# Second and third cross-attention: another order of the projections inside a step, and a later masked key copy

**Profile.** How to read it: one execution, slowest core, us unless ns; L and a number is a source line. 1 busy time by engine, 2 the same in 40 slices (tenths; PEclk the granted TensorE clock), 3 DMA queues, 4 the chain that set the end, 5 groups by cost and what they waited for, 6 DMA issues and landing times. The chain is left out here.

```text
span 2828.1 us, 40494 instructions
## 1 busy us (share of the span) xinstructions
PE 2204.2 (78%) x12940; PEld 1456.0 (51%) x12941; DVE 1253.9 (44%) x3716; ACT 1066.9 (38%) x2765; POOL 1007.7 (36%) x1008
## 2 busy tenths in 40 slices
PE   7999859960999688886999888886602988669797
PEld 5666534530555355564666555554201555458553
DVE  6777556640111366654221555544363000145532
ACT  4666611110333166664222566665100222045232
POOL 6887633323111155553000443444201233128400
PEclk9999979985999899998999999998655999875699
DMA  3110000006111200002000000000022333323101
GB/s 122 48 39 9 1 27 0 0 12 242 50 38 41 83 13 16 16 2 71 7 0 0 23 9 16 9 2 1 32 89 91 82 92 92 73 88 95 38 0 60
DMA packets 82769, 122.05 MB, mean 43 GB/s; under 512 B 12044, under 2 KB 66095, under 8 KB 79024
## 3 DMA queue, kind: packets, MB, share of 16 engines
q1 hardware_dynamic: 72768, 103.06, 11.3%
q0 software_dynamic: 9552, 16.95, 2.7%
q10 hardware_dynamic: 288, 0.00, 0.0%
HBM read 89.42 MB, written 31.48 MB: 43 GB/s over the span
## 5 line engine op out<-in xcount | busy, mean ns | idle before, releaser
L712 ACT ACTIVATE a_p<-a_s_ps,a_negm 128x128 f32<-128x128 f32 x1536 | 443.1, 420 | 199.2 <-DVE a_negm L516 117.7
L419 POOL TENSOR_TENSOR a_fold<-a_p 128x512 f32<-128x512 f32 x192 | 243.9, 1270 | 166.9 <-ACT a_p L712 166.9
L884 PE MATMUL a_w_ps<-c_ident,a_p 128*128 128x128 f32 x1536 | 244.7, 289 | 35.3 <-ACT a_p L712 32.8
L884 PEld LDWEIGHTS a_w_ps<-c_ident,a_p 128*128 128x128 f32 x1536 | 187.9, 148 | 93.5 <-ACT a_p L712 54.1
L162 PE MATMUL f_h_ps<-f_xT,f_w 128*128 128x512 f32 x512 | 225.6, 599 | 9.2 <-ACT f_xT L132 4.8
L665 ACT ACTIVATE a_pT<-a_w_ps 128x512 f32<-128x512 f32 x256 | 161.1, 630 | 95.3 <-PE a_w_ps L884 93.1
L139 ACT ACTIVATE f_h<-f_h_ps,f_b 128x512 f32<-128x512 f32 (+1 forms) x128 | 88.0, 688 | 255.6 <-PE f_h_ps L162 255.6
L516 DVE TENSOR_REDUCE a_negm<-a_s_ps 128x4 f32<-128x512 f32 x256 | 162.3, 677 | 46.5 <-PE a_s_ps L875 46.5
L162 PEld LDWEIGHTS f_h_ps<-f_xT,f_w 128*128 128x128 f32 x512 | 97.8, 193 | 127.0 <-issue 126.6
L520 DVE CUSTOM_DVE_ANT_0 a_s_ps<-a_s_ps,in_sb_rel 128x128 f32<-128x128 f32 x512 | 130.6, 320 | 60.0 <-PE a_s_ps L875 60.0
L1361 DVE SCALAR_TENSOR_TENSOR ro_h<-ro_u_ps,ro_xs,ro_sg 128x512 f32<-128x512 f32 x39 | 29.3, 751 | 244.9 <-PE ro_u_ps L1422 244.9
(11 more groups left out here) (375 smaller groups left out, 4433.9 us busy)
## 6 DMA issues: line engine op xcount, KB each, us to landing
ce_w<-in_f_w SPq DMA_DIRECT2D x16, 1024.0 KB, 8.0
in_sb_cT<-in_ctxT SPq DMA_DIRECT2D x16, 512.0 KB, 4.2
ga_nm<-neg_max_dram SPq DMA_DIRECT2D x64, 128.0 KB, 3.0
slot_rows<-pad SPq DMA_DIRECT2D x13, 387.0 KB, 6.8
ro_xs<-slot_rows SPq DMA_DIRECT2D x39, 129.0 KB, 2.1
rows_dram<-rows SPq DMA_DIRECT2D x4, 1056.0 KB, 12.0
x_sb<-in_x SPq DMA_DIRECT2D x4, 1024.0 KB, 9.3
ro_wg<-in_f_gate SPq DMA_DIRECT2D x1, 4096.0 KB, 13.8
```

The costliest lines, as they stand in the source:

```text
L419: G_.tensor_tensor(fold1[:, two, :, :], p[:, u % 2, two, :, 0:S // 2], p[:, u % 2, two, :, S // 2:S], ALU.add).then_inc(s["fold1"], 1)
L712: e = nc.scalar.activation(p[:, u % 2, i, a, :], s_ps[:, i, a, :], ACT.Exp, scale=(1.0 if rel is None else -1.0), bias=negm[:, u % 2, i, a ...
L884: last = nc.tensor.transpose(bank(u, i)[:, a * P:(a + 1) * P], p[:, u % 2, i, a, :], ident[:, :])
```

**Old kernel.**

| what | value |
|---|---|
| time, median of 3 | 2836.16 us |
| profiled execution, its own time | 2830.27 us |
| its span in the trace | 2828.1 us |
| PE busy | 2204.2 us (78%) |
| VectorE busy | 1253.9 us (44%) |
| ScalarE busy | 1066.9 us (38%) |
| GpSimd busy | 1007.7 us (36%) |
| mean granted TensorE clock | 0.884 |

**Computes.**

```python
x = x + tanh(g_xattn[1]) * _L1_xattn_ref(ctx, ctx, layernorm(x), ...)   # a1
x = x + tanh(g_xattn[2]) * _L2_xattn_ref(layernorm(x), ctx, ctx, mask, ...)   # a2

# a1
v = (value @ Wv + bv); k = (key @ Wk + bk); q = (query @ Wq + bq)      # split into heads
attn = softmax(einsum('bqhd,bkhd->bhqk', q, k) / sqrt(HEAD_DIM))
out = einsum('bhqk,bkhd->bqhd', attn, v) @ Wo + bo
# a2: no biases, but
scores = q k^T / sqrt(D_K) + rel_bias; scores = where(mask, scores, -1e9)
```

**Modification.** The plan of a1 and a2 swaps keys and x in steps 0 and 1 of each four: x is in slot 0, keys in slot 1. Values and queries stay where they were. VectorE's masked key copy moves from before the output scaling (`oT_out`) to behind it and behind norms and statistics, ahead of the residual. ScalarE reads the unit of slot 0 right after the exponents of group 1, ahead of those of group 2 (in a2 also ahead of the copy of transposed probabilities 0).

```diff
-            plan = ((("k0", 0), ("x0", 0)), (("k1", 0), ("x1", 0)), (("v0", 0), ("q0", 0)), (("v1", 0), ("q1", 0)))
+            plan = ((("x0", 0), ("k0", 0)), (("x1", 0), ("k1", 0)), (("v0", 0), ("q0", 0)), (("v1", 0), ("q1", 0)))
...
# VectorE
-                if not rope:
-                    for ch, n in units[0:1]:
+                if behind and not rope:
+                    oT_out(u - 1)
+                if rope:
+                    for ch, n in units[1:2]:
                         work(ch, n)
-                    if behind:
-                        oT_out(u - 1)
-                for ch, n in units[1:2]:
-                    work(ch, n)
                 for t in norms_at(u):
                     norm(t)
...
                     stats(t)
                     means(t)
+                if not rope:
+                    for ch, n in units[1:2]:
+                        work(ch, n)
                 if behind:
                     residual(u - 1)
...
# ScalarE
                 if live:
                     exponents(u, 1)
+                for ch, n in units[0:1]:
+                    work(ch, n)
+                if live:
                     if rel is not None:
                         pT_out(u, 0)
                     exponents(u, 2)
-                for ch, n in units[0:1]:
-                    work(ch, n)
-                if live:
                     if rel is not None:
                         pT_out(u, 1)
```

**Outcome.** Faster: a run takes 3.0% less time than it did.

The changed kernel took 2753.01 us (median of 4 runs, 2748.82 to 2753.61), the kernel before 2835.95 us beside it: a ratio of 0.9703, with a 95% interval of 0.9687 to 0.972.

The account below looks back on a forecast made before the run. TensorE closes a loop between engines, so its slot 1 waits are paid in full. Savings of 38 us in a2 and 16 us in a1 make 54, taken as 50: 2786 us, 8 times in 10 between 2766 and 2812 us.

Parts of the forecast that it names:

- What bounds the steps: In a1 and a2, a loop between engines closed by TensorE, so its waits in slot 1 are paid in full.
- the clock's term: In a2 key steps, most of the output projection's slowdown (1.97 against 1.13 us) comes back, 0.7 us a step.
- value steps without the clock: In value steps, ScalarE reads values one exponent group earlier, saving 1.1 us a step in a2, 0.65 in a1.
- key steps without the clock: In key steps, x's transposes enter slot 0, the key unit fills the wait: 0.9 us saved in a2, 0.5 in a1.
- The masked copy off the chain: In key steps, VectorE's masked key copy has until the next step's slot 0; no size of its own given.
- The rival: In 28 key steps, late ScalarE and VectorE key copies hold back the next step, about 2850 us; chance of slower 0.04.
- the rotary layer: The first attention, claimed to be untouched by the change.

**Why the prediction was wrong in size and right in direction.**

Main cause: ScalarE reads the slot-0 projection out of its PSUM bank one exponent group earlier, so that TensorE, which has to reuse that bank in slot 1, can go on sooner. (An exponent group is four exponentials in a row, 1.21 us; slots 0 and 1 are the places of the two projections in a step.) Moved alone, in the kernel before, this one read gave 2757.25 us against 2838.0 us: 80.8 us, where the whole change gave 82.9 us (2835.95 to 2753.01 us). With it TensorE's wait for values was gone, and its wait for keys in a2 fell from 2.23 to 0.84 us a step.

In a1 and a2 (the second and third attention) 14 steps each make keys and x (key steps) and 14 make values and queries (value steps), in two slots of a step that share a PSUM bank. Keys are read out by ScalarE and then, as the masked copy, by VectorE. A fall is a stretch in which TensorE's granted clock is at about half. TensorE transposes the probabilities in four groups, transposes 0 to 3; the key unit is the projection of the keys, and the swap is the exchange of keys and x between the slots.

What bounds the steps: right. The prediction said that what TensorE waits for in slot 1 is paid in full. The waits for VectorE's key copy (31.2 us in 14 key steps of a2) and for ScalarE's value copy (16.2 us in 12 of its value steps) are gone. Value steps, in which nothing takes the wait's place, are shorter by more than it (1.53 for 1.35 us in a2); in key steps the key unit takes most of its place, as forecast.

The sum, term by term. Measured values are sums of step lengths before less after, for the 14 key and 14 value steps of a layer; the clock's term is what the steps with a fall took beyond the undisturbed length of their kind.

| term | forecast us | measured us |
|---|---|---|
| value steps without the clock, a1 + a2 | 9.1 + 15.4 | 12.4 + 21.4 |
| key steps without the clock | 7.0 + 12.6 | 9.3 + 14.1 |
| clock | 0 + 9.8 | 5.4 + 19.5 |
| sum | 54 (50 taken) | 82.1 |

- The step that failed most is the size of the clock's term, 9.8 us where 24.9 were measured: 15 of the 28 us that the sum lacks. The prediction took one key step's slow output projection (1.97 for 1.13 us), called it 0.7 us per key step of a2 and gave a1 and the value steps nothing. The lengths of all steps could have been read from the same trace: a fall cost 1.3 to 1.7 us, because the half clock, from 1644.5 to 1648 us in that step, slowed transpose 3 and the mask matmuls too, and 14 steps of a2 (10 key, 4 value) and 4 of a1 had one. That idle time in the key steps brings them in a2 is shown from two sides: with useless matmuls in the key steps' wait and nothing else moved, a2 lost its falls in steps 4 to 26 and the kernel got faster (2822.09 against 2833.33 us); with the key steps' wait kept and the value steps' removed, 15 falls stayed in a2, 11 of them in key steps and none in a value step. In a1 the same kernel had falls in 8 key steps and the kernel before in 4, at the same wait in them (25.8 and 25.9 us in all); why, no run shows. The Trainium skill, "TensorE: Matmul & The Clock Gate", section "A second HAM failure mode: psum-queue depth-cycling", tells of a kernel in which cycling through PSUM banks makes TensorE idle briefly between groups and its clock go up and down. This trace agrees: bank waits of 2.23 and 1.35 us, 16 falls in 32 steps.
- Value steps were 9 us too low. The wait in the profile's row was 1.35 us in a2 and 0.8 us in a1; the prediction credited 1.1 and 0.65 us of it without a reason. The query projection of a2 in fact starts 1.53 us earlier in its step (6.82 us behind the scores before, 1655.44 - 1648.62; 5.29 us after): the wait is counted from the modelled end of the matmuls ahead, 0.66 us behind their start, while the next group can start 0.49 us behind it. The a2 step got shorter by 1.53 us, 11.95 to 10.42. With the early read in value steps alone these steps became shorter by the same 33.9 us without the clock; that the kernel's time fell by nearly that, 34.1 us, is luck, as falls went in its value steps (5.4 us) and its key steps took 8.9 us more.
- Key steps were 4 us too low, also by gaps read instead of starts: from the start of transpose 1 to the reciprocals' transposes it took 3.38 us before (1640.25 to 1643.63) and 2.31 us after (1640.57 to 1642.88), 1.07 and not 0.9 us. Their mechanism held only in part as the prediction put it: it credited the swap, by which the 0.65 us of transposes go into slot 0 and the key unit fills the place of the wait. The swap with the late masked copy but without the early read took 2850.77 us, 12.8 us more than the kernel before: the key unit then waits 1.36 us for the copy of x. And with the early read alone the a2 key step was even shorter, 10.11 us, than with all three parts, 10.42: keys in slot 0 are multiplied while TensorE would wait for exponents anyway (0.75 and 0.65 us in the changed kernel's step). In a1 it is the other way round, 9.59 against 9.16 us: VectorE there has two copies of its own to make first, and with the early read alone TensorE still waited 23.2 us for keys, 25.9 us before. So beyond the early read, swap and late copy gain 14 x 0.43 = 6 us in a1 and lose 14 x 0.31 = 4 us in a2 by the medians. Summed over the traced key steps it is 10.6 us gained (2 falls among them) and 2.5 us lost. By these traces, as far as one execution of each kernel tells, the early read gives 73.3 of the 82.1 us of the two layers, and swap and late copy the rest.
- The masked copy off the chain: right, and with keys in slot 1 it is needed. With this copy alone put back ahead of the output scaling, the changed kernel took 2804.82 us, since VectorE then waited 46.4 us in a2 for ScalarE's half.
- The rival, that the two late key copies hold back the next step: it did not come about. VectorE waited 8.3 us in a2 for ScalarE's key copy, 0.33 us in the step looked at, and no wait of TensorE in a2 was put down to either copy. Its figure of about 2850 us does not follow from its terms either: 28 x 0.8 us is 22 us, on top of 2836 us.

Nothing of this touches the first attention, the rotary layer, as forecast: its last score reduction starts at 354.6 us before and at 353.0 us after.

The order of moves that a reader should take from this: the projection behind a wait was not the first thing to move. ScalarE's copy of the keys stood behind an exponent group that started at 1640.51 us and started itself at 1641.51 us, while TensorE had ended the projection at 1639.52 us; with the read moved ahead of that group, VectorE's copy did not wait for it at all. Each engine runs its queue in program order (of ScalarE, VectorE and GpSimd the Trainium skill, "PSUM — Partial Sum Buffer", section "Engine vs sequencer instructions", says the same), so the place of one read in ScalarE's order set when TensorE could go on: in value steps directly, in a2's key steps through VectorE's half, which waited 1.24 us for ScalarE's.

**What to carry to other kernels.**

Where a bank's next writer waits, look in the reader's queue for what stands ahead of the read and doesn't have to: one read moved ahead of one group of exponents was worth 80.8 us. Size such a gain from start to start in the timeline, not by the idle time in the wait rows, and look at the length of every step: two levels of one kind of step (11.49 and 12.8 us) are the clock's doing, and here the slow level went when the waits went. When a change has three parts, price them apart; here one carried nearly all, the other two without it were a loss of 12.8 us, and the late masked copy took away a cost of some 50 us that the swap would have brought.

**What was not expected of the hardware.**

- The granted clock falls to half behind the wait, when TensorE is at work again, not in it (1.00 from 1640 to 1644.5 us with a wait of 2.23 us, 0.53 from 1644.5 to 1648 us).
- The longest single wait does not tell whether the clock falls: in the kernel before, 10 of the 14 key steps of a2 with a wait of 2.23 us had a fall, and 4 of the 14 value steps with one of 1.35 us; with the swap but without the early read all 14 key steps had one, 13 of them with waits of 0.75, 0.65 and 1.35 us.
- Adding 3.19 us of useless matmuls to each key step of a2 but the first (and a shorter filler in a1) made the kernel 0.3% faster (2822.09 against 2833.33 us; ratio 0.9968, 0.9941 to 0.9995).
